# Scan rows stored in token order and gathered by inverse rank, in an eight-image convolution and scan kernel

## The chip, the cores and the metric

The kernel runs on one core of a Trainium2 chip, in one launch. The metric is the device time of that core in microseconds (us), lower being better. The profile is one execution of the program recorded by the hardware profiler. Its engines are called PE (TensorE, matrix products), DVE (VectorE), ACT (ScalarE), POOL (GpSimd) and SP (SyncE, which here only issues DMAs).

## The reference

Eight images of 512 channels and 32x32 = 1024 tokens pass four residual layers. Each layer works on the group-normalized input (`_gn`, 32 groups).

```python
x = x + _L0_conv_ref(_gn(x), ...)   # 5x5 local correlation, 1x1 convolution, relu
x = x + _L1_conv_ref(_gn(x), ...)   # the scan layer, below
x = x + _L2_conv_ref(_gn(x), ...)   # 1x1 convolution
x = x + _L3_conv_ref(_gn(x), ...)   # 1x1 convolution
```

The scan layer, cut to what matters here:

```python
xz = silu(in_proj_w @ x + in_proj_b)
x_ssm, res, gate = split(xz, 3)                    # 512 channels each
xf = silu(depthwise_conv3(x_ssm))                  # along the 1024 tokens
perm = _mobius_perm(mobius, H, W)                  # per head: argsort of a score of the token's place
x_h = _gather_last(xf.reshape(B, 2, 256, N), perm)
dbc = dbc_w @ xf + dbc_b                           # per head: dt, B (8), C (8)
dt, B_t, C_t = softplus(dbc[0]), dbc[1:9], dbc[9:17]   # all gathered by perm too
y_h = _selective_scan(x_h, dt, A, B_t, C_t, D)     # h = exp(dt*A)*h + dt*B*x ; y = C.h + D*x
y = _gather_last(y_h, argsort(perm))               # back to image order
y = y * silu(gate) + res
return silu(out_proj_w @ y + out_proj_b)
```

The permutation depends on the weights alone, so it is the same for all eight images. There are two heads, each with its own.

## The kernel before

Every engine has one hand-written program. `images` runs `image(m, z)` once for image 0, six times in a loop of two images a turn, and once for the last image (`last=True`). Engines meet only at semaphores: `wait(eng, name, m, n)` waits until the count called `name` has reached `n` for image `m`. The order of the work on an engine is the order in which the code is written; nothing reorders it.

In one image PE does, in this order: the 24 units of the input projection (`in_unit`, called in groups by `filler`), the transposes of the convolved channels to token rows (`tokens`), for each head the sums of dt (`scan_sums`), the factor transposes, the chunk matrices and the state increments (`scan_inner`), the scan output (`scan_y`), then the transposes of the outputs back to channels (`y_chunk(k, half)`) and the output projection (`out_part(u, k)`, eight units u of four products each), then the correlation of the next image (`gram_of`), layer 2, layer 0 of the next image, and layer 3. Products of the input projection are placed as filler between steps of the scan: nine units stand between the last `tokens` and `scan_sums(0)`, two follow `scan_sums(0)`, one follows `scan_sums(1)`, two follow `scan_inner(1)`, and one stands among the `out_part` calls.

The rows of the scan are kept in `rows4`, for each head and each chunk of 128 tokens: 256 channels of x (`DH`) and 17 further columns (dt, dt times B, and C), 273 float32 in all, or 1092 bytes a row. ACT writes the 256 columns (`tok_evac`, count `tok_ev`); DVE writes the 17 others in a chain that ends with the count `row_ready` (L1044). Then the rows are brought into scan order through DRAM (`d_scan`): POOL issues 16 indirect DMAs, each scattering 128 rows to the place given by `rank` (L416), and when those of a head have landed SP loads the head's rows back in one DMA (L337). DVE's `scan_masks(h)` waits for this load.

For each head DVE's `scan_factors` makes the arguments of three exponentials (`exponents`, L1194), ACT computes them (`scan_exp`, L608), and DVE multiplies weights in (L1202, L1204). ACT also computes the chunk decays `gam` (`scan_decays`, L603) and copies the transposed factors out of PSUM (`scan_factors` on ACT, L614 and L618); PE's chunk products wait for the third of these four copies. DVE's `scan_states` (L1233, L1236) runs the states from chunk to chunk, POOL's `diagonal` (L422) builds a mask matrix that it adds at its end. The outputs go to DRAM by SP (L341) and POOL gathers them back in image order (`gather`, L433).

In the last third of this stage DVE gates the eight half-chunks (`gated(n, k, half)`, L1066 and L1068), and PE's `out_part` calls wait for the counts `y_res` of these. The rows of the next image are loaded meanwhile (L347, four DMAs of 512 KB, issued when PE has finished the scan), and DVE takes their statistics for normalization (`input_stats`, L783 and L789, then `variance` and `bias`). ACT then normalizes (`normalize`, L508 and L511), DVE splits the result into two float16 parts (`split`, L829), and `gram_of` waits for the fourth split.

The ranks come from counting comparisons on DVE (`count_ranks`): head 0 before image 0, head 1 in image 0 between `row_ready` and `scan_masks(0)`.

## Time and profile before

| | us |
|---|---|
| median of 3 runs | 1976.46 (1974.46 to 1977.31) |
| the profiled execution, its own time | 1974.81 |
| its span | 1973.0 |
| PE busy | 1750.1, 89% of the span |
| DVE, ACT, POOL busy | 1090.8, 856.2, 414.6 |
| one image (from one image's first scatter to the next image's) | 228.8 |

The profile is read from the engine that is busy most: of PE's idle time one asks what ended it, and then why that work was late. The idle time of the other engines costs nothing by itself.

### The profile page before, as it was taken

The page shows a single profiled execution, that of the slowest core. Times are in us where ns is not written, and L with a number is a line of the kernel's source. Part 1 is how long each engine was busy: PE and PEld are TensorE (multiplying, and loading weights), DVE is VectorE, ACT ScalarE, POOL GpSimd, SP SyncE. Part 2 cuts the span into 40 slices and gives each one's busy share as a digit, 9 for nine tenths or more (in the row PEclk, how much of TensorE's full clock was granted, in tenths as well). Part 3 has the DMA queues.
Part 4 walks back from the last instruction along what each step waited for, and adds up shares of the span by engine and source line. Part 5 has one row for each costly group of instructions (what it writes and reads, how often), then busy time and mean ns, then how long its engine had stood idle before and what let it go on. Part 6 is the DMA issues. An engine that isn't in the chain of part 4 may idle for free.

```text
span 1973.0 us, 23517 instructions
## 1 busy us (share of the span) xinstructions
PE 1750.1 (89%) x8558; PEld 952.8 (48%) x8558; DVE 1090.8 (55%) x2115; ACT 856.2 (43%) x1045; POOL 414.6 (21%) x419
## 2 busy tenths in 40 slices
PE   0539799999899999999999988999999999999877
PEld 0315445455445454455554554454544554545533
DVE  4765657525765347545575256643475455653544
ACT  3335423554344534455334534445345543345331
POOL 0211230132210330113301321103301132113210
PEclk9869999999999999999999999999999999999988
DMA  6200231122211231013311221112310133112201
GB/s 232 56 1 24 90 107 36 43 69 84 78 25 44 91 128 25 27 46 98 104 36 43 89 90 53 24 44 92 128 29 29 42 98 102 36 43 92 67 19 43
DMA packets 120455, 128.61 MB, mean 65 GB/s; under 512 B 51715, under 2 KB 100931, under 8 KB 120078
## 3 DMA queue, kind: packets, MB, share of 16 engines
q1 hardware_dynamic: 105998, 90.58, 14.6%
q0 software_dynamic: 12288, 34.68, 5.3%
q10 hardware_dynamic: 2048, 1.76, 0.3%
q8 instruction: 72, 1.18, 0.3%
q14 instruction: 49, 0.40, 0.1%
HBM read 66.99 MB, written 60.01 MB: 64 GB/s over the span
## 4 chain that ended last, share of the span: by engine, by line
PE 55%; DVE 13%; issue 13%; ACT 10%; DMA 5%; POOL 3%; SPq 1%; DVEq 0%; ACTq 0%; POOLq 0%
PE bank L1276 53%; DMA rows<-d_scan 3%; POOL d_scan L416 3%; ACT work L511 2%; DVE bn L783 2%; ACT buf_a L508 2%; DVE gate L1066 1%; DMA d_scan<-rows,rank 1%; ACT work L543 1%; PE bank L1411 1%; ACT buf_b L622 1%; DVE gate L1068 1%; DMA w_out<-in_woutt 1%; SPq L293 1%; DVE x_even L1194 1%
## 5 line engine op out<-in xcount | busy, mean ns | idle before, releaser
L1276 PE MATMUL bank<-buf_a,win_hi 128*128 128x512 f16 x1536 | 460.4, 382 | 11.1 <-DVE buf_a L829 8.1
L1276 PE MATMUL bank<-buf_b,w_hi 128*128 128x512 f16 x1024 | 307.7, 382 | 18.3 <-DVE buf_b L829 17.4
L1276 PE MATMUL bank<-buf_a,win_lo 128*128 128x512 f16 x768 | 292.9, 381 | 0.0
L1276 PE MATMUL bank<-gate,w_out 128*128 128x512 f32 x512 | 231.6, 598 | 18.9 <-DVE gate L1068 18.9
L1276 PEld LDWEIGHTS bank<-buf_a,win_hi 128*128 128x128 f16 x1536 | 149.1, 98 | 200.0 <-issue 25.9
L416 POOL DMA_INDIRECT d_scan<-rows,rank x128 | 127.3, 994 | 356.6 <-DVE rows L1044 310.2
L1276 PE MATMUL bank<-buf_b,w_lo 128*128 128x512 f16 x512 | 195.6, 382 | 0.0
L554 ACT ACTIVATE res<-bank,par 128x512 f32<-128x512 f32 x64 | 48.9, 776 | 286.7 <-PE bank L1276 286.6
L1276 PEld LDWEIGHTS bank<-buf_b,w_hi 128*128 128x128 f16 x1024 | 100.2, 99 | 138.3 <-DVE buf_b L829 19.2
L1276 PEld LDWEIGHTS bank<-gate,w_out 128*128 128x128 f32 x512 | 92.9, 190 | 127.4 <-issue 95.4
L1276 PE MATMUL bank<-buf_a,w_hi 128*128 128x512 f16 x512 | 154.3, 383 | 0.0
L433 POOL DMA_INDIRECT rows<-d_y,rank x128 | 124.8, 975 | 107.3 <-DMA d_y<-buf_b 71.9
L371 POOL TENSOR_TENSOR st<-st,minus_half 128x4 f32<-128x4 f32 x32 | 33.1, 1034 | 492.0 <-DVE st L816 326.9
L1276 PE MATMUL bank<-buf_a 128*128 128x256 f16 (+1 forms) x768 | 95.0, 292 | 40.0 <-DVE buf_a L829 40.0
L1066 DVE TENSOR_TENSOR gate<-bank,gate 128x512 f32<-128x512 f32 x64 | 43.9, 687 | 155.4 <-PE bank L1513 155.4
L1276 PEld LDWEIGHTS bank<-buf_a,win_lo 128*128 128x128 f16 x768 | 75.6, 98 | 91.9 <-issue 2.2
L829 DVE TENSOR_TENSOR buf_b<-work,buf_b 128x1024 f16<-128x1024 f32 x64 | 78.3, 1223 | 60.6 <-ACT work L511 52.4
L1276 PEld LDWEIGHTS bank<-buf_a 128*128 128x128 f16 x768 | 79.6, 108 | 58.4 <-DVE buf_a L829 42.2
L829 DVE TENSOR_TENSOR buf_a<-work,buf_a 128x1024 f16<-128x1024 f32 x64 | 78.3, 1224 | 44.9 <-ACT work L511 44.9
L1276 PE MATMUL bank<-buf_a,w_lo 128*128 128x512 f16 x256 | 98.0, 383 | 0.0
L554 ACT ACTIVATE buf_b<-bank,par 128x512 f32<-128x512 f32 x64 | 49.7, 777 | 95.5 <-PE bank L1276 95.5
L1009 DVE TENSOR_SCALAR res<-buf_b,par 128x1024 f32<-128x1024 f32 x32 | 26.0, 813 | 108.9 <-ACT buf_b L554 108.9
(226 smaller groups left out, 2826.6 us busy)
## 6 DMA issues: line engine op xcount, KB each, us to landing
rows<-d_scan SPq DMA_DIRECT2D x16, 1092.0 KB, 5.8
d_y<-buf_b SPq DMA_DIRECT2D x64, 256.0 KB, 2.1
d_gram<-rows SPq DMA_DIRECT2D x32, 260.0 KB, 2.4
x_even<-in_x SPq DMA_DIRECT2D x16, 512.0 KB, 5.4
x_odd<-in_x SPq DMA_DIRECT2D x16, 512.0 KB, 5.3
out_x<-x_even SPq DMA_DIRECT2D x16, 512.0 KB, 3.0
out_x<-x_odd SPq DMA_DIRECT2D x16, 512.0 KB, 2.6
rows<-d_norm SPq DMA_DIRECT2D x8, 532.0 KB, 3.9
```

What stands on the lines that cost most here:

```text
L293: eng.dma_start(v, src[k * P:(k + 1) * P, :]).then_inc(s["w_in_" + name], 16)
L371: eng.tensor_tensor(st[g][:, :, 4], st[g][:, :, 3], minus_half.broadcast_to([P, KC]), ALU.pow).then_inc(s[f"gn_rstd{g}"], 1)
L416: eng.indirect_dma_start(d_scan[h], bass.IndirectOffsetOnAxis(ap=rank[:, h, t:t + 1], axis=0), rows4[:, h, t, :], None).then_inc(s[f"scatt ...
L433: eng.indirect_dma_start(ytok[h][:, t, :], None, d_y[h], bass.IndirectOffsetOnAxis(ap=rank[:, h, t:t + 1], axis=0)).then_inc(s[f"y_in{h}{2 ...
L508: act(gn_hi_of[g][:, k, :], x[:, k, :], ACT.Identity, bias=st[g][:, k, 5:6], scale=st[g][:, k, 4:5]).then_inc(s[f"gn_hi{g}"], 1)
L511: act(normed[:, k % 2, :], x[:, k, :], ACT.Identity, bias=st[g][:, k, 5:6], scale=st[g][:, k, 4:5]).then_inc(s[f"gn_norm{g}"], 1)
L554: act(dst, ps[in_bank[q]][:, :], ACT.Silu, bias=par[:, col:col + 1], scale=inv("in")).then_inc(s["in_evac"], 1)
L783: eng.bn_stats(bn[g][:, k, half, :], x[:, k, half * HALF:(half + 1) * HALF]).then_inc(s[f"gn_raw{g}"], 1)
L829: TT(gn_lo_of[g][:, k, :], normed[:, k % 2, :], gn_hi_of[g][:, k, :], ALU.subtract).then_inc(s[f"gn_split{g}"], 1)
L1009: TS(dst, src[:, 1:N + 1], w[1], par[:, BCONV + k:BCONV + k + 1], ALU.mult, ALU.add).then_inc(s["conv_mac"], 1)
L1066: TT(gate[:, k, c], ps[yt_bank[k][half]][:, :], gate[:, k, c], ALU.mult).then_inc(s["y_gate"], 1)
L1276: return eng.matmul(out, lhsT, rhs, start=start, stop=stop, skip_group_check=True, **kw)
```

## The change

The change has four parts.

1. **Transport of the scan rows.** The rows are now stored in token order by plain DMAs of SP, the 256 channel columns of a head as soon as ACT has written them (`x_store`), and the 17 others after `row_ready`, in pieces of 68 bytes. POOL then gathers them in scan order, eight indirect DMAs a head, with `order`, the inverse of `rank`. `order` is made once: POOL scatters the token numbers to `d_order` by `rank` (`order_out`), SP loads them (`order_in`) and POOL casts them to integers. For head 0 this happens before image 0, for head 1 within image 0, between the two heads' gathers.
2. **Scan order on ACT and DVE.** `scan_decays` comes after the exponentials of its head, on ACT; the units of filler that ACT evacuated between exponentials and factor copies come after the copies. DVE's `scan_factors` no longer waits for `fac_gam`; `scan_states` does, at its second chunk. The third set of exponent arguments is made after the first product.
3. **Gating.** On DVE `input_stats` of the next image stands before `gated(4)` in place of after `gated(5)`, and `variance` before `gated(6)`. PE's filler unit, `y_chunk(2, 0)` and `y_chunk(3, 0)`, the two products of unit 4 and `gn_sum` are placed anew.
4. **ACT after the gating.** The first `normalize` of the next image comes after three evacuations of output units in place of four.

The diff, cut to its core:

```diff
@@ SP
             def image(m, z, last=False):
                 first = is_first(m)
+                def x_store(h):
+
+                    wait(eng, "tok_ev", m, 2 * h + 2)
+                    eng.dma_start(d_scan[h].rearrange("(c p) r -> p c r", p=P)[:, :, 0:DH], rows4[:, h, :, 0:DH]).then_inc(s[f"x_stored{h}"], 16)
+
+                x_store(0)
+                wait(eng, "row_ready", m, 1)
                 for h in range(HEADS):
-                    wait(eng, f"scattered{h}", m, 16 * NT)
-                    eng.dma_start(rows4[:, h], d_scan[h].rearrange("(c p) r -> p c r", p=P)).then_inc(s[f"scanrows{h}"], 16)
+                    eng.dma_start(d_scan[h].rearrange("(c p) r -> p c r", p=P)[:, :, DH:ROW], rows4[:, h, :, DH:ROW]).then_inc(s[f"p_stored{h}"], 16)
+                x_store(1)
+                if first:
+                    order_in(1)
@@ POOL
-                wait(eng, "row_ready", m, 1)
-                wait(eng, "tok_ev", m, KC)
-                eng.nop(nofuse=True)
                 for h in range(HEADS):
+                    if first and h:
+                        order_out(h)
                     if first:
-                        eng.wait_ge(s["p_rank"], h + 1)
-                        eng.nop(nofuse=True)
-                    for t in range(NT):
-                        eng.indirect_dma_start(d_scan[h], bass.IndirectOffsetOnAxis(ap=rank[:, h, t:t + 1], axis=0),
-                                               rows4[:, h, t, :], None).then_inc(s[f"scattered{h}"], 16)
+                        eng.wait_ge(s[f"order_in{h}"], 16)
+                        eng.tensor_copy(order[:, h, :], order_f[:, h, :, 0]).then_inc(s["order_ev"], 1)
+                        eng.wait_ge(s["order_ev"], h + 1)
+                    wait(eng, f"x_stored{h}", m, 16)
+                    wait(eng, f"p_stored{h}", m, 16)
+                    eng.nop(nofuse=True)
+                    for c in range(NT):
+                        eng.indirect_dma_start(rows4[:, h, c, :], None, d_scan[h],
+                                               bass.IndirectOffsetOnAxis(ap=order[:, h, c:c + 1], axis=0)).then_inc(s[f"gathered{h}"], 16)
@@ ACT
-                scan_decays(0)
                 for n in range(3):
                     scan_exp(0, n)
+                scan_decays(0)
+                scan_factors(0)
                 filler(2)
-                scan_factors(0)
-                filler(1)
-
+
+                scan_exp(1, 0)
+                scan_exp(1, 1)
+                scan_y(0, 0)
+                scan_exp(1, 2)
+                scan_y(0, 1)
                 scan_decays(1)
-                scan_y(0, 0)
-                scan_exp(1, 0)
-                scan_y(0, 1)
-                scan_exp(1, 1)
                 scan_y(0, 2)
                 scan_y(0, 3)
-                scan_exp(1, 2)
                 scan_factors(1)
-                filler(2)
+                filler(3)
@@ DVE, scan_factors and scan_states
-                wait(eng, "fac_gam", m, h + 1)
...
+                    if c == 1:
+                        wait(eng, "fac_gam", m, h + 1)
@@ PE
+                filler(1)
                 out_part(3, 0)
                 out_part(3, 1)
-                wait(eng, "y_res", m, 4)
-                out_part(4, 0)
-                filler(1)
-                out_part(4, 1)
                 y_chunk(2, 0)
                 wait(eng, "in_evac", m, 24)
                 y_chunk(3, 0)
+                wait(eng, "y_res", m, 4)
+                out_part(4, 0)
+                out_part(4, 1)
+                if not last:
+                    gn_sum(m + 1, 0)
                 wait(eng, "y_res", m, 5)
```

The function `order_out(h)` is the loop of eight indirect DMAs of two columns of token numbers to `d_order[h]` after the wait for `p_rank`; `order_in(h)` is one DMA on SP after the wait for these eight.

**The scan of both heads on ACT.** The rows show ACT in image 0 from the last evacuation before the scan. `gam` are the decays, `x_odd` and `scan_tmp` from L608 (L640 in the changed kernel) the exponentials, `x_odd<-bank` the four factor copies, `res` the evacuated filler units, `buf_b` the scan output. Before:

```order
L603 ACT_TABLE_LOAD
L603 ACTIVATE gam<-bank,a_col 8x8
L608 ACTIVATE x_odd<-x_odd 128x1024 x2
L608 ACTIVATE scan_tmp<-scan_tmp 128x512
L554 ACT_TABLE_LOAD
L554 ACTIVATE res<-bank,par 128x512 x2
L614 ACTIVATE x_odd<-bank,cst 128x512 x2
L618 ACTIVATE x_odd<-bank 128x512 x2
L554 ACTIVATE res<-bank,par 128x512
```

The same place in the changed kernel:

```order
L640 ACT_TABLE_LOAD
L640 ACTIVATE x_odd<-x_odd 128x1024 x2
L640 ACTIVATE scan_tmp<-scan_tmp 128x512
L635 ACTIVATE gam<-bank,a_col 8x8
L646 ACTIVATE x_odd<-bank,cst 128x512 x2
L650 ACTIVATE x_odd<-bank 128x512 x2
L586 ACT_TABLE_LOAD
L586 ACTIVATE res<-bank,par 128x512 x2
```

A table load and two evacuations have moved from ahead of the four copies to behind them, and the decays from ahead of the exponentials to behind them.

**The gating on DVE.** The rows show DVE in image 0 from the fifth gated half-chunk; `st` and `bn` with `x_odd` are the statistics of image 1. Before:

```order
L1066 TENSOR_TENSOR gate<-bank,gate 128x512
L1068 TENSOR_TENSOR gate<-gate,res 128x512
L783 BN_STATS bn<-x_odd 128x6 x4
...
L803 TENSOR_TENSOR st<-st 128x4
L1066 TENSOR_TENSOR gate<-bank,gate 128x512
L1068 TENSOR_TENSOR gate<-gate,res 128x512
L809 COPY st<-bank 128x4x2
```

The same statistics in the changed kernel, from their first row:

```order
L815 BN_STATS bn<-x_odd 128x6 x4
...
L835 TENSOR_TENSOR st<-st 128x4
L1098 TENSOR_TENSOR gate<-bank,gate 128x512
L1100 TENSOR_TENSOR gate<-gate,res 128x512
L1098 TENSOR_TENSOR gate<-bank,gate 128x512
L1100 TENSOR_TENSOR gate<-gate,res 128x512
L841 COPY st<-bank 128x4x2
```

Four half-chunks are now gated ahead of the statistics in place of six, and two stand between them and `variance` (the COPY) in place of one.

## Rows read from the trace of the kernel before

**Rows 1.** Busy time of each engine in one image (us).

```profile
421.70:650.50 228.80, 215.89 (x1070) 118.21 (x1069) 126.52 (x240) 103.51 (x128) 49.87 (x51) 0.99 0.21 65
```

**Rows 2.** What PE waited for, whole span: us in total, times, longest.

```profile
PE bank L1276 <- DVE buf_a L829: 48.1, 12, 20.4
...
PE bank L1276 <- DVE gate L1068: 18.9, 30, 1.2
...
PE bank L1276 <- ACT x_even L618: 9.8, 8, 1.9
...
PE bank L1276 <- DVE scan_tmp L1179: 5.8, 8, 1.9
```

**Rows 3.** Timeline, image 2: scatter of head 0 (POOL), first masks (DVE).

```profile
650.54 1.06 POOL L416 DMA_INDIRECT d_scan<-rows,rank  x1 [37.12 <-DVE rows L1044]
...
659.51 0.96 POOL L416 DMA_INDIRECT d_scan<-rows,rank  x1 [0.30 <-issue]
...
668.57 0.29 DVE L1175 TENSOR_TENSOR mv<-rows,cst 128x128 f32<-128x128 f32 x1 [18.86 <-DMA rows<-d_scan]
```

**Rows 4.** DMA issues of the page: count, KB each, median us to landing.

```profile
d_y<-buf_b SPq DMA_DIRECT2D x64, 256.0 KB, 2.1
...
rows<-d_norm SPq DMA_DIRECT2D x8, 532.0 KB, 3.9
...
rows<-d_y,rank POOLq DMA_INDIRECT x128, 2.7
```

**Rows 5.** Timeline, image 2, head 0 of the scan, DVE and PE.

```profile
672.80 2.35 DVE L1194 TENSOR_TENSOR x_odd<-bank,amat 128x1024 f32<-128x1024 f32 x2 [3.00 <-ACT gam L603]
...
684.34 0.41 DVE L1233 COPY work<-bank 8x256 f32<-8x256 f32 x1 [0.82 <-PE bank L1276]
...
681.22 2.05 PE L1276 MATMUL bank<-x_odd 128*128 128x128 f32 x16 [1.92 <-ACT x_odd L618]
```

**Rows 6.** Timeline, image 2, head 1 of the scan, DVE and PE.

```profile
694.43 2.35 DVE L1194 TENSOR_TENSOR x_odd<-bank,amat 128x1024 f32<-128x1024 f32 x2 [5.29 <-issue]
...
697.38 0.67 PE L1276 MATMUL bank<-rows,work 128*128 128x256 f32 x2 [0.45 <-ACT buf_b L622]
```

**Rows 7.** Timeline, image 2, gating: PE, DVE, ACT; last line: landing of L347 at 722.8.

```profile
736.55 2.84 PE L1276 MATMUL bank<-gate,w_out 128*128 128x512 f32 x6 [1.16 <-DVE gate L1068]
...
746.80 11.43 PE L1276 MATMUL bank<-gate,w_out 128*128 128x512 f32 x26 [0.71 <-DVE gate L1068]
...
761.01 6.76 PE L1276 MATMUL bank<-buf_a 128*128 128x192 f16 x48 [2.79 <-DVE buf_a L829]
...
737.74 2.46 DVE L783 BATCH_NORM_STATS2 bn<-x_odd 128x6 f32<-128x512 f32 x4
...
743.49 0.69 DVE L1066 TENSOR_TENSOR gate<-bank,gate 128x512 f32<-128x512 f32 x1
...
748.16 1.23 ACT L508 ACTIVATE buf_a<-x_odd,st 128x1024 f16<-128x1024 f32 x1
...
DMA to landing us min/median/max: 5.8/6.2/6.7
```

**Rows 8.** Timeline, image 0: PE at `scan_sums(0)`; head 1's rank, last scatter, masks; PE's clock.

```profile
206.43 0.49 PE L1276 MATMUL bank<-mv,cst 128*128 128x128 f32 x2 [1.91 <-DVE scan_tmp L1179]
...
205.07 0.17 DVE L914 CAST rank<-rank_sum 128x8 int32<-128x8 f32 x1
...
215.83 0.96 POOL L416 DMA_INDIRECT d_scan<-rows,rank  x1 [0.30 <-issue]
...
224.17 0.29 DVE L1175 TENSOR_TENSOR mv<-rows,cst 128x128 f32<-128x128 f32 x1 [7.04 <-DMA rows<-d_scan]
...
225.00:230.00 5.00, 3.65 (x12) 1.65 (x13) 3.66 (x9) 0.00 (x0) 0.00 (x0) 0.66 0.00 0
```

**Rows 9.** Timeline before image 0: ranks of head 0, POOL's first residual addition.

```profile
107.75 0.17 DVE L914 CAST rank<-rank_sum 128x8 int32<-128x8 f32 x1
...
120.28 1.26 POOL L393 TENSOR_TENSOR x_even<-x_even,work 128x512 f32<-128x512 f32 x1 [25.27 <-ACT work L535]
```

More of the change, by code:

```diff
@@ L191, in build @@
         d_scan = [nc.dram_tensor(f"d_scan{h}", (N, ROW), F32, kind="Internal").ap() for h in range(HEADS)]
+        d_order = [nc.dram_tensor(f"d_order{h}", (N, 2), F32, kind="Internal").ap() for h in range(HEADS)]
         d_score = nc.dram_tensor("d_score", (P, HEADS * NT), F32, kind="Internal").ap()
@@ L393, in l0_adds, with order_out @@
                     eng.tensor_tensor(X[z][:, o, c], X[z][:, o, c], tmp[:, u % 3, :], ALU.add).then_inc(s["l0_add_pool"], 1)
+            def order_out(h):
+                eng.wait_ge(s["p_rank"], h + 1)
+                eng.nop(nofuse=True)
+                for t in range(NT):
+                    eng.indirect_dma_start(d_order[h], bass.IndirectOffsetOnAxis(ap=rank[:, h, t:t + 1], axis=0),
+                                           const("token")[:, 2 * t:2 * t + 2], None).then_inc(s[f"order_out{h}"], 16)
             def image(m, z, last=False):
@@ L645, in image @@
                 if not last:
-                    for u in range(4):
+                    for u in range(3):
                         out_evac(m, u)
                     normalize(m + 1, 0, 0, X[1 - z])
+                    out_evac(m, 3)
+                    normalize(m + 1, 0, 1, X[1 - z])
                     out_evac(m, 4)
-                    normalize(m + 1, 0, 1, X[1 - z])
                     normalize(m + 1, 0, 2, X[1 - z])
@@ L1076, in image @@
                 if not last:
-                    input_stats(m + 1, 1 - z)
+                    variance(m + 1, 0)
                 gated(6, 2, 1)
-                if not last:
-                    variance(m + 1, 0)
                 gated(7, 3, 1)
@@ L1169, in scan_masks @@
                 dt, _, cst_c = scan_columns(h)
[L1170 removed]
+                wait(eng, f"gathered{h}", m, 16 * NT)
                 wait(eng, "fac_mm", m, 2 * h)
@@ L1195, in exponents @@
                        a.broadcast_to([P, cols, S]), ALU.mult).then_inc(s["fac_arg"], 1)
-                for n in range(3):
-                    exponents(n)
+                exponents(0)
+                exponents(1)
                 p4 = pfac.rearrange("p (c g s) -> p c g s", c=NT, g=G)
@@ L1427, in scan_sums @@
                     wait(eng, "fac_mv", m, 4 * h + 4)
+                    if h:
+                        wait(eng, "fac_gam", m, 1)
                     r = rows4[:, h]
@@ L1539, in image @@
                 y_chunk(3, 0)
+                wait(eng, "y_res", m, 4)
+                out_part(4, 0)
+                out_part(4, 1)
+                if not last:
+                    gn_sum(m + 1, 0)
                 wait(eng, "y_res", m, 5)
@@ L1549, in image @@
                         y_chunk(2 + u, 1)
-                if not last:
-                    gn_sum(m + 1, 0)
                 wait(eng, "y_res", m, 7)
```

19 lines of the change are left out of this document (15 added, 4 removed).

## The prediction, on record before the changed kernel ran

> **What bounds the kernel now.** I read the busy time of one image first: PE is busy 215.89 of 228.80 us, at a granted clock of 0.99 [rows 1]. So PE sets the pace, and an edit of this kind can give back at most the 12.9 us of idle time in each image. Next comes the list of what PE waited for [rows 2], where the reader is to see four sums. DVE's splits (L829) cost 48.1 us in 12 waits, most of it ahead of image 0, but 2.79 of it stands in image 2 in front of the correlation [rows 7]. Waits for gated half-chunks (L1068) cost 18.9 us, about 2.5 an image. Waits for ACT's factor copies (L618) cost 9.8 us in the four images that have x_even there, so 2.45 an image: 1.92 in head 0 [rows 5] and, by difference, 0.53 in head 1. Waits for the first masks, which wait for the scan rows, cost 5.8 us in eight images [rows 2]. The last of these is small, and that is the reading that matters most for the title of the change: transport takes from 650.54, the first scatter, to 668.57, when DVE begins the masks [rows 3], 18 us, but nine filler units on PE cover nearly all of it. DVE's 18.86 us of idle time there costs nothing.
>
> **Transport, images 1 to 7.** Removed: 16 scatters and 2 loads. Added: 4 stores and 16 gathers. Both stores of x start before or beside the end of the 17-column chain; only `p_stored0` is on the path. No row stores 68-byte pieces. Its 1024 pieces land in 2.1 us if they cost no more than the output store with its 1024 pieces of 1 KB, and in 3.9 us if they cost as much as the load of 1024 pieces of 532 bytes [rows 4]; I take the middle, 3.0, since neither row is nearer. SP can issue the store about when POOL began to scatter, 650.54 less POOL's own delay, which comes back behind the landing; so the first gather starts at 650.5 + 3.0 = 653.5. Eight scatters took from 650.54 to the eighth start at 659.51, so 8.97 [rows 3]; eight gathers at the same pace reach the last start at 662.5, and it lands 2.7 us later [rows 4], at 665.2 (664.3 to 666.1 by the bounds; 669.2 if every landing were as slow as the longest one behind a 2 MB load, 6.7 [rows 7]). DVE's masks then start about 3 us sooner than 668.57. PE gains only the wait that it had: 5.8 us less image 0's 1.91 [rows 8], over seven images, 0.55 an image. Head 1's rows land some 10 us after head 0's, at 675.5, and are first read behind DVE's work of head 0, about 680: hidden by about 4.5 us of it.
>
> One rule speaks against this step. By the Trainium skill (DMA: Bandwidth & Descriptors, Specifications) a DMA needs pieces of at least 512 bytes for line rate, and below that the engine reads, modifies and writes. By that rule the packed store would take up to twice its 3.9 us; the head-0 rows would land at about 670 and the sum below would be some 12 us smaller.
>
> **The scan, images 1 to 7.** Head 0: DVE started its arguments at 672.80, 3.00 us of waiting that ended with the decays on ACT [rows 5]. Without that wait it starts with PE's sums, 0.6 us sooner. ACT no longer loads a table and evacuates two units ahead of the factor copies, so head 0 should look like head 1, where nothing stood ahead of them: idle 0.53 in place of 1.92 [rows 2, 5]. That would be 1.4 us. But the states then need DVE, which still has the arguments, the block products and head 1's masks ahead of the first state copy; that copy had 0.82 us of idle time before it [rows 5], plus 0.25 from the earlier start. I therefore count 0.75, DVE being late next. Head 1: DVE sat 5.29 us until `gam` [rows 6]; it now starts right behind the states of head 0, under PE's filler. ACT can then evacuate the first two outputs as PE finishes them, which removes the 0.45 wait [rows 6] and a smaller gap before it: 0.8. The waits for the fourth output and for the copies, 0.53, stay. Sum 0.55 + 0.75 + 0.8 = 2.1 an image, 14.7 in seven images. The moved filler evacuations lie behind the copies, where ACT idles for several us before PE asks for the banks: nothing.
>
> **Gating, images 0 to 6.** In times of image 2, all of it 2.1 sooner at first. The statistics took 743.49 - 737.74 = 5.75 us [rows 7] and now stand ahead of `gated(4)`. They need the next image: its last DMA was issued at 722.8 and landed up to 6.7 us later [rows 7], 729.5, so 727.4 now. They end at 733.15, two rows of gating take 1.4, and PE may go on at 734.65. Before it went on at 736.55, so at 734.45 with the first gain only: the statistics cost 0.2 here. But behind that point it is repaid. From 736.55 to 746.80 PE took 10.25 us, with waits of 0.71 and about 0.3 for `gated(7)` and `gated(6)` (2.5 an image less 1.16, 0.71 and the first gate's 0.4 [rows 2, 7]), with `gn_sum`, which now stands ahead of the wait where PE has time to spare, and with a slower restart behind the waits, 0.25 each by my estimate. The two gates no longer stand behind statistics, so 10.25 - 0.71 - 0.3 - 0.25 - 0.25 = 8.7 is left. The long row of output products starts at 743.35 in place of 746.80 and ends 11.43 later [rows 7], at 754.8. ACT's first `normalize` started at 748.16 and the correlation at 761.01, 12.85 later [rows 7]; `bias` is now ready at 740.5 and the third evacuation at 741.3, so the chain ends at 741.3 + 12.85 = 754.15, or 754.65 with the later places of the evacuations. It is just covered by PE, and the 2.79 wait goes too; without that cover, each us costs 7. The correlation starts at 754.8 in place of 761.01, 6.2 sooner, of which 2.1 is the scan's: 4.0 from gating, 28 in seven images. Image 7 has no statistics; it loses only the first of these waits, about 1.1.
>
> **Image 0.** `order_out(0)` is eight scatters behind rank 0 at 107.9, the last done by about 118.7, before POOL's first addition at 120.28 [rows 9]: hidden, with 1.6 us of cover, and one us for each one beyond. Head 1 is not hidden. Before: rank at 205.2, last scatter started 215.83, load, masks at 224.17 [rows 8]. Now the last scatter lands at 218.5; the load of order takes 2.1 to 3.9 (3.0); POOL's cast and its semaphore some 1.0 (an estimate: more than POOL's 0.30 between two issues [rows 3], less than one whole output gather's landing, 2.7); eight gathers 8.97 and the landing 2.7. That is 234.2, 10 us later (9 to 12), and PE waits for it in the states. Behind the shorter wait of before the granted clock was 0.66 over 5 us [rows 8], a loss of 1.7 us; I take 1.3 more for the longer one, between nothing and the same again. The scan's later 0.8 is gained here too. POOL's mask matrix of head 0 moves behind the gathers, to 235, and is still there before the states end. Cost 10.6 + 1.3 - 0.8 = 11.1.
>
> **Sum.** -14.7 - 28 - 1.1 + 11.1 = -32.7, against the profiled execution's own 1974.81: 1942.1. Its span is 1.8 us shorter than that time, and the median of the runs is 1.65 above it, within 0.1%; I predict 1942.
>
> **Rivals.** *Late gathers.* If 68-byte stores are slow, or gathers land late beside the 1 MB store of head 1 that now shares their engines, PE waits again at `scan_sums(0)`. PE needs the landing by about 668, half a us before DVE's 668.57 [rows 3]; a landing at 670.7 costs 2.7 x 7 = 19, so 1961. For it: the bound of 669.2 above. Against: the pace of POOL, 1.27 us for 140 KB, leaves the DMA engines room. *Gating gives less.* The statistics stand exactly on the path to `gated(4)`; if the load of the next image lands 2 us later, beside gathers of head 1, 14 us go, 1956. *More than forecast.* The landing 6.7 is the slowest seen in that place; with one of 5.2 the statistics cost nothing, and image 0 may lose 9: about 1934. *Slower than before.* The gain of the two stages is 6.1 an image and image 0's loss is 11.1, so it breaks even when head 0's rows are (14.7 + 28 + 1.1 - 11.1) / 7 = 4.7 us later than PE needs them, at 672.7. That takes a gather pace of 2.2 us in place of 1.27, as it would be if the DMA engines and not POOL set it. At 2.4 us the rows land at 675, and the time is about 1988. Scatter rows kept POOL's pace, and the gathers of the outputs did too, so I give it little. *No change* is the same mechanism near its point, or the change of order doing nothing while image 0 pays.
>
> **Chances.** Forecast 0.52; more than forecast 0.13; late gathers 0.14; less gating 0.11; slower 0.07; no change 0.03. The likeliest gives 1942. Its own terms move by 1 us an image in either direction (7) and 2 in image 0, so 1933 to 1951; the range that leaves out no more than 2 in 10 takes in both middling rivals, 1928 to 1964. A measurement of this kernel tells a change of about 0.2%, 4 us, from none. Faster by more: 0.89 by the cases, less a little for what I did not think of, 0.88; same 0.04; slower 0.08.
>
> **What would show it.** In the profile after: no wait for the masks at `scan_sums(0)` in images 1 to 7; 0.5 in place of 1.92 before head 0's chunk products, with a new wait of about 0.6 at the states; DVE's 5.29 gone; a wait for the gate of 1 to 1.5 us an image and no longer 2.5; none for the split before the correlation; an image every 222.7 us; and in image 0 a wait of about 16 us in the states. It is wrong if the masks of head 0 start later than 668.3 in image 2's times, if DVE begins the statistics later than 2 us before PE ends its filler work, or if the correlation still waits.

## The result, and the profile of the changed kernel

The changed kernel takes 1927.73 us (median of 8 runs, 1923.98 to 1932.46), the kernel before 1976.49 us beside it (8 runs, 1974.46 to 1979.47): a ratio of 0.9753, with a 95% interval of 0.9741 to 0.9765. It is faster, by 48.8 us. Forecast were 1942 with a range from 1928, so the median lies 0.27 us below the range: the direction was right, the size too small. The profiled execution of the changed kernel took 1932.33 us, the second longest of its runs, with a span of 1930.5; against the profiled execution of before it is 42.5 us shorter. What follows takes those 42.5 us apart.

First one image, from the first `y_chunk` of image 2 to that of image 3: 220.8 us in place of the 228.8 of [rows 1], where 222.7 were forecast (the same stretch behind images 1, 3 and 5 takes 222.9 to 223.6, for a reason that comes below; columns: window, its length, then busy time of PE, PEld, DVE, ACT and POOL, the granted clock, the DMA share and GB/s).

```profile
718.24:939.04 220.80, 213.49 (x1069) 117.46 (x1070) 126.78 (x240) 104.16 (x127) 49.80 (x51) 1.00 0.24 67
```

PE's busy time fell too, from 215.89 to 213.49, for the same matmuls. A wait that is removed can't do that; a clock can: at the lower of its two levels, 1.2 in place of 2.4 GHz, the same matmuls take longer. The list of what PE waited for, over the whole span (total, times, longest), answers to [rows 2]:

```profile
PE bank L1310 <- DVE buf_a L861: 31.6, 12, 21.1
...
PE bank L1310 <- DVE st L835: 20.0, 7, 6.8
PE bank L1310 <- DVE work L1270: 19.3, 13, 14.7
...
PE bank L1310 <- DVE gate L1100: 9.9, 15, 1.0
...
PE bank L1310 <- ACT x_even L650: 4.3, 8, 0.5
```

The splits fell from 48.1 to 31.6 us, the gates from 18.9 to 9.9, the factor copies from 9.8 to 4.3 (in the images that hold them in `x_even`; those with `x_odd` have the same two numbers). `st`, the statistics, rose from 17.3 to 20.0, which the odd images below explain, and `work`, the states, rose from 6.8 to 19.3, of which 14.7 is one wait, in image 0. The masks, 5.8 us in eight waits before, are left in image 0 alone.

The scan of image 2, POOL, DVE and PE (start, length, engine, line and operation; in brackets the idle time before it and what ended it), answers to [rows 3, 5]:

```profile
654.60 1.02 POOL L446 DMA_INDIRECT rows<-d_scan,order  x1 [41.15 <-DMA d_scan<-rows]
...
663.43 0.95 POOL L446 DMA_INDIRECT rows<-d_scan,order  x1 [0.30 <-issue]
...
666.28 0.29 DVE L1207 TENSOR_TENSOR mv<-rows,cst 128x128 f32<-128x128 f32 x1 [16.53 <-DMA rows<-d_scan,order]
...
679.37 2.05 PE L1310 MATMUL bank<-x_odd 128*128 128x128 f32 x16 [0.53 <-ACT x_odd L650]
683.71 1.61 PE L1310 MATMUL bank<-rows,x_odd 128*8 128x256 f32 x6 [0.46 <-DVE work L1270]
```

DVE waits 16.53 us for the rows where it waited 18.86, so they come 2.3 us sooner against its own work; PE waits 0.53 for the copies in place of 1.92, and 0.46 at the states, where it had waited 0.21. The landings of the two stores of 68-byte pieces in this image are next (min, median, max):

```profile
DMA to landing us min/median/max: 4.1/4.7/5.4
```

The forecast took 3.0, between 2.1 and 3.9. They took 4.1 (head 0's, the one on the path) and 5.4 (head 1's), with the 1 MB store of head 1 issued right behind them.

Now the gating. In image 2 (PE), answering to [rows 7]:

```profile
734.45 2.84 PE L1310 MATMUL bank<-gate,w_out 128*128 128x512 f32 x6 [1.03 <-DVE gate L1100]
...
738.86 15.62 PE L1310 MATMUL bank<-gate,w_out 128*128 128x512 f32 x36
754.79 5.09 PE L1310 MATMUL bank<-buf_a 128*128 128x192 f16 x48 [0.31 <-DVE buf_a L861]
```

One gate wait is left, the other is gone, and the wait before the correlation is 0.31 in place of 2.79. The row to stop at is the last: the same 48 matmuls take 5.09 us where they took 6.76. The granted clock of the correlation's first 5 us, ahead of image 1 in the kernel before, then ahead of image 3 in the changed kernel, says why:

```profile
303.47:308.47 5.00, 5.00 (x34) 3.96 (x35) 4.00 (x13) 0.00 (x0) 0.00 (x0) 0.66 0.00 0
```
```profile
754.79:759.79 5.00, 5.00 (x50) 4.61 (x51) 4.08 (x13) 0.41 (x1) 0.00 (x0) 1.00 0.01 3
```

PE is busy throughout both windows; in the first it runs part of the time at 1.2 GHz and gets through 34 matmuls, in the second at 2.4 GHz and gets through 50. In the kernel before, this stood at all seven correlations, and once more in the scan of image 5, behind the wait of 1.92 us for the factor copies. I call each such stretch at 1.2 GHz a fall of the clock.

Images 1, 3 and 5 are another case. The gating of image 1, DVE and PE:

```profile
504.72 2.47 DVE L815 BATCH_NORM_STATS2 bn<-x_even 128x6 f32<-128x512 f32 x4 [3.43 <-DMA x_even<-in_x]
```
```profile
510.59 0.39 PE L1310 MATMUL bank<-st,cst 128*128 128x8 f32 x2 [0.83 <-DVE st L835]
512.01 4.54 PE L1310 MATMUL bank<-gate,w_out 128*128 128x512 f32 x6 [1.03 <-DVE gate L1100]
...
956.41 4.50 PE L1310 MATMUL bank<-gate,w_out 128*128 128x512 f32 x6 [1.03 <-DVE gate L1100]
...
1399.79 4.54 PE L1310 MATMUL bank<-gate,w_out 128*128 128x512 f32 x6 [1.03 <-DVE gate L1100]
```

DVE waits 3.43 us for the next image; PE then waits 0.83 and 1.03, and the six products take 4.54 us in place of 2.84, in images 3 and 5 (the last two rows) as in image 1. Over 509.05:514.05 the granted clock is 0.86, over the next 5 us 0.80. The four loads of image 1 land between 4.3 and 7.5 us after their issue, and the statistics wait for the last of them:

```profile
DMA to landing us min/median/max: 4.3/5.6/7.5
```

In images 1, 3 and 5 this last landing comes 9.3 to 10.1 us after the image's first `y_chunk`, in the even ones 8.4 to 8.9. The statistics wait for it in every image; only behind the later ones does PE wait for them too, and only there does the clock fall.

Image 0, PE and DVE, answers to [rows 8]:

```profile
207.35 0.49 PE L1310 MATMUL bank<-mv,cst 128*128 128x128 f32 x2 [1.91 <-DVE scan_tmp L1211]
...
237.62 2.73 PE L1310 MATMUL bank<-rows,x_odd 128*8 128x256 f32 x6 [14.72 <-DVE work L1270]
```
```profile
235.41 0.29 DVE L1207 TENSOR_TENSOR mv<-rows,cst 128x128 f32<-128x128 f32 x1 [16.75 <-DMA rows<-d_scan,order]
```

The masks of head 1 start at 235.41 (forecast 234.2, before 224.17) and PE waits 14.72 us in the states.

**The account.** I call clock loss what PE loses by the falls: half of its busy time at 1.2 GHz, added up from the first `y_chunk` of image 0 to that of image 7. One fall costs 1.7 us, as the window of 0.66 above (5.00 x 0.34) and the six products (4.54 - 2.84) both show. The kernel before has eight falls there, 13.7 us in all; the changed kernel has three, 5.1 us, all in the gating of images 1, 3 and 5.

| part, in the two profiled executions | forecast | measured |
|---|---|---|
| scan and transport, images 1 to 7, without clock loss | -14.7 | -19.5 |
| gating, images 0 to 6, without clock loss | -28.0 | -24.7 |
| image 7's gating | -1.1 | -1.0 |
| image 0, up to its first `y_chunk` | +11.1 | +11.3 |
| clock loss, 13.7 to 5.1 | 0 | -8.6 |
| sum | -32.7 | -42.5 |

The stage lengths come from the starts of `y_chunk` and of the correlation in each image: their sum over images 0 to 6 falls from 281.7 to 262.1 for gating and from 1323.2 to 1290.0 for the rest, and the clock loss of each is taken out.

### The profile page after: what moved, and what is told of

Same layout as the page of the kernel before. It is cut to its first block, busy times and chain, and to the rows that moved or that the text cites. A ratio compares the mean times of both kernels' runs of the same rounds, so it can differ in the third digit from the quotient of the medians.

```text
span 1930.5 us, 23583 instructions
## 1 busy us (share of the span) xinstructions
PE 1736.3 (90%) x8558; PEld 950.1 (49%) x8558; DVE 1091.9 (57%) x2115; ACT 859.8 (45%) x1045; POOL 429.0 (22%) x437
## 4 chain that ended last, share of the span: by engine, by line
PE 61%; DVE 13%; issue 10%; ACT 9%; DMA 4%; SPq 2%; POOL 1%; DVEq 0%; POOLq 0%; ACTq 0%
PE bank L1310 59%; ACT buf_a L540 2%; ACT work L543 2%; DVE bn L815 2%; DMA x_odd<-in_x 1%; DMA x_even<-in_x 1%; ACT work L575 1%; ACT rows L599 1%; PE bank L1445 1%; DVE gate L1098 1%; DMA w_out<-in_woutt 1%; DVE mv L1208 1%; SPq L297 1%; DVE wmax L782 1%; DVE buf_a L861 1%
## 5 line engine op out<-in xcount | busy, mean ns | idle before, releaser
L1310 PE MATMUL bank<-buf_a,win_hi 128*128 128x512 f16 x1536 | 460.3, 382 | 11.1 <-DVE buf_a L861 8.2
L446 POOL DMA_INDIRECT rows<-d_scan,order x128 | 123.1, 962 | 378.8 <-DMA d_scan<-rows 342.7
L1310 PE MATMUL bank<-buf_a 128*128 128x256 f16 (+1 forms) x768 | 82.7, 269 | 23.4 <-DVE buf_a L861 23.4
L575 ACT ACTIVATE work<-bank,par 128x512 f32<-128x512 f32 x64 | 43.6, 682 | 106.8 <-PE bank L1310 106.8
L1310 PEld LDWEIGHTS bank<-buf_a 128*128 128x128 f16 x768 | 73.1, 100 | 36.1 <-DVE buf_a L861 28.1
```

What stands on the lines that cost most here:

```text
L446: eng.indirect_dma_start(rows4[:, h, c, :], None, d_scan[h], bass.IndirectOffsetOnAxis(ap=order[:, h, c:c + 1], axis=0)).then_inc(s[f"gath ...
L575: act(tmp[:, u % 3, :], ps[out_bank[u]][:, :], ACT.Silu, bias=par[:, BOUT + o:BOUT + o + 1]).then_inc(s["out_evac"], 1)
L1310: return eng.matmul(out, lhsT, rhs, start=start, stop=stop, skip_group_check=True, **kw)
```

## The experiments

Theory after the result: the waits that went had a low clock behind them, which the forecast did not price. Rival: the sum of many small waits in PE's queue that no row names.

**e1: the clock by itself.** The kernel before, with 26 small products into an unused corner of a bank ahead of the correlation.

```diff
                     wait(eng, "out_evac", m, 5)
+                    for n in range(26):
+                        mm(ps[7][:, 384:512], w_hi["L2"][:, n % KC, 0:P],
+                           w_hi["L3"][:, n % KC, 0:P], True, True)
                     gram_of(m + 1, lambda: gn_sum(m, 2))
```

> The kernel before, with 26 products of 128 columns whose result nothing reads put between the last output product and the correlation, where PE waits 2.79 us for DVE's fourth split in seven images. Theory A (the clock): the first half of the correlation took 6.76 us before and 5.09 us after because PE had stood still ahead of it and its granted clock was 0.75 there, 1.00 after. Kept busy through the same wait, it should take about 5.1 us with a granted clock of 1.00, and the time should fall by 7 x 1.67 = 11.7 us, to about 1965, ratio 0.994, although nothing waits less. Rival B (what shares the time with the correlation): it was slower because DVE's splits, statistics and ACT's work stand differently beside it. Then 6.7 us stay, and the time stays within 2 us of before, or rises by what the 26 products overshoot the wait.

Measured: 1974.65 us (10 runs), ratio 0.9990 [0.9978, 1.0001]. The products cover half of the wait, and the correlation is at full speed in all seven images:

```profile
988.35 5.09 PE L1276 MATMUL bank<-buf_a 128*128 128x192 f16 x48 [1.34 <-DVE buf_a L829]
```

But the time hardly moved. I first took the masks for the reason: PE reached them sooner and waited 12.3 us for them in place of 5.8. Half of the answer is another row, 147 us behind this correlation, in the scan of image 4, where PE had always waited 1.92 us for ACT's factor copies:

```profile
1133.35:1138.35 5.00, 3.08 (x23) 2.84 (x22) 4.86 (x9) 3.91 (x7) 1.96 (x1) 0.87 0.00 0
1138.35:1143.35 5.00, 4.79 (x22) 2.70 (x21) 2.49 (x7) 0.00 (x0) 0.00 (x0) 0.79 0.00 0
```

The clock now falls there, in three of seven images, and once behind a wait of 2.26 us for the masks: four falls, 6.8 us. The sum closes: of the 13.7 us that were lost 6.8 are still lost and 6.5 went to the masks, which leaves 0.4, and the seven stretches from a correlation to the next first `y_chunk` are 0.5 us shorter in all.

**e2 to e4: the parts alone.** e2 is part 1 (transport), e3 part 2 (scan order), e4 parts 3 and 4 (gating and ACT's order), each with its pieces of the diff of the change and the rest as before. A line or two of each:

```diff
# e2, POOL
-                        eng.indirect_dma_start(d_scan[h], bass.IndirectOffsetOnAxis(ap=rank[:, h, t:t + 1], axis=0),
-                                               rows4[:, h, t, :], None).then_inc(s[f"scattered{h}"], 16)
+                        eng.indirect_dma_start(rows4[:, h, c, :], None, d_scan[h],
+                                               bass.IndirectOffsetOnAxis(ap=order[:, h, c:c + 1], axis=0)).then_inc(s[f"gathered{h}"], 16)
# e3, ACT and DVE
-                    wait(eng, "fac_mm", m, 2 * h + 2)
+                    wait(eng, "fac_arg", m, 3 * h + 3)
...
-                wait(eng, "fac_gam", m, h + 1)
# e4, DVE
+                if not last:
+                    input_stats(m + 1, 1 - z)
                 gated(4, 2, 0)
                 gated(5, 3, 0)
                 if not last:
-                    input_stats(m + 1, 1 - z)
+                    variance(m + 1, 0)
```

> Part 1 alone: rows stored in token order and gathered; the orders of ACT, DVE and PE as before. By the sum of the prediction it loses 11.9 in image 0 and gains 0.55 x 7 = 3.9: 8 us slower than before, about 1984, ratio 1.004. A rival that gives the transport a part of the 48 us gained would have it at or below 1976. The masks of head 0 should start 2 to 3 us sooner, with PE's wait at the sums gone in images 1 to 7, and about 16 us of waiting in the states of image 0.

> Part 2 alone: the scan order of ACT and DVE. Predicted 0.75 + 0.8 = 1.55 an image, 12 us in eight images: 1964, ratio 0.994. The trace of the changed kernel showed 2.5 an image from correlation to output transposes with 0.55 of it transport's, so 2.0 an image and 16 us by that reading: 1960. If the scan order only works with the sooner rows, under 6 us.

> Parts 3 and 4 alone: statistics ahead of the second half of the gating, PE's order there, and the sooner first normalization. Predicted 4.0 in each of seven images and 1.1 in the last: 29 us without the clock, 1947. With the clock of the correlation (1.67 in seven images) 41 us, less about 2.6 in the three odd images, where the changed kernel waited longer for the next image's load and restarted slowly: 33 us, about 1943, ratio 0.983. If most of the 48 us is the interplay of the parts, under 20.

Measured: e2 1976.9 us (10 runs), ratio 1.0001 [0.9990, 1.0011]; e3 1954.12 (4 runs), 0.9892 [0.9871, 0.9913]; e4 1949.48 (4 runs), 0.9864 [0.9848, 0.9881]. So the gathers, which name the change, are worth nothing by themselves: what they give the later images (12.3 us in the profiled execution, of which 6.8 are clock and 5.5 are transport), image 0 takes (13.8). The clock loss in their profiles is 6.8, 3.4 and 8.5 us, against 13.7. e3, which got 10.3 us of the clock back, is faster than the 1960 to 1964 that I expected; e4, where I had expected 1943, got back only 5.2. In e3, which does not touch the correlation, five of the seven slow correlations are gone. The correlations of images 2, 3 and 4 in e3, PE:

```profile
528.48 5.09 PE L1277 MATMUL bank<-buf_a 128*128 128x192 f16 x48 [2.80 <-DVE buf_a L828]
...
753.62 5.09 PE L1277 MATMUL bank<-buf_a 128*128 128x192 f16 x48 [2.79 <-DVE buf_a L828]
...
980.33 6.76 PE L1277 MATMUL bank<-buf_a 128*128 128x192 f16 x48 [2.79 <-DVE buf_a L828]
```

The same wait of 2.79 us, as in the kernel before, stands ahead of fast ones and a slow one. Nor do the other waits of the image decide it: ahead of the correlations at 528.48, 980.33 and 1433.58 all waits over 0.15 us of the last 60 us are the same to 0.01 us, and the first of these is fast, the other two slow. In e4, which has taken that wait away, the clock falls in the scan of three images behind the 1.92 us wait, and twice in gating. A fall thus belongs to no single wait. Its place moves when other waits change, but no run here settles what decides it between two equal images.

**e5: the transport with e1's products.** The test of the masks: with the rows sooner, PE does not wait for them.

> The kernel before with the transport of the changed one (part 1 alone, which alone gave 0) and the 26 small products ahead of the correlation (which alone gave 2.4 us of the 11.7 that the faster correlation freed). Theory: the 11.7 us were swallowed by the wait for the rows of head 0, which rose to 12.3 us there; with the transport 2.5 us sooner that wait stays under 2 us in all, and most of the 11.7 is seen: 1964 to 1968, ratio 0.994 to 0.996. Rival: the freed time goes back elsewhere (a lower clock later in the image): 1972 to 1977, and the wait for the masks small all the same.

Measured: 1974.78 us (10 runs), ratio 0.9988 [0.9979, 0.9998]. The forecast from the masks failed, the rival held: PE waits for no mask outside image 0, yet only 2 us are gained over e2. The clock loss is the same as in e2, 6.8 us: the falls have moved to the 1.92 us wait, in four images (two windows of the scan of image 5):

```profile
1371.42:1376.42 5.00, 3.08 (x20) 2.35 (x19) 4.38 (x8) 2.61 (x5) 1.96 (x1) 0.86 0.00 0
1376.42:1381.42 5.00, 4.70 (x19) 1.78 (x18) 2.92 (x7) 0.00 (x0) 0.00 (x0) 0.80 0.00 0
```

**e10 and e11: both waits covered.** e10 is e5, e11 is e1, each with the same 26 products also here:

```diff
+                    if h == 0:
+                        for n in range(26):
+                            mm(ps[7][:, 384:512], w_hi["L2"][:, n % KC, 0:P],
+                               w_hi["L3"][:, n % KC, 0:P], True, True)
                     for half in range(2):
                         wait(eng, "fac_ptq", m, 4 * h + (3 if half == 0 else 4))
```

> The kernel before with the new transport and 26 small products at two places: ahead of the correlation (as in e5) and ahead of head 0's chunk products, where PE waits 1.92 us for ACT's copies. Theory: the clock fell in each image at one of these two waits, and products at the first alone moved the fall to the second (5.1 us lost in all, by the trace of e5); with both covered no clock below 1.00 is left in images 0 to 6 and the time is 5 us under e5: 1968 to 1971. Rival: the fall moves once more, to another place of the image, and the time is that of e5, 1975.

> The kernel before with the same products at the same two places, its transport unchanged. Theory: no low clock in images 0 to 6, so the 13.6 us lost by the trace of before are free, but PE now arrives sooner at the masks and waits there for some 6.5 us of it as in e1: 1969 to 1972. Rival: as for the other kernel, 1975.

Measured: e10 1967.28 us (4 runs), ratio 0.9941 [0.9920, 0.9963]; e11 1964.81 (4 runs), 0.9931 [0.9910, 0.9951]. From the first `y_chunk` of image 0 on, neither has a clock loss left. The same place in e10, and in e11's trace the copies' wait:

```profile
1364.71:1369.71 5.00, 4.53 (x47) 3.57 (x44) 4.18 (x8) 2.25 (x5) 1.96 (x1) 1.00 0.01 3
```
```profile
1366.09 2.05 PE L1276 MATMUL bank<-x_even 128*128 128x128 f32 x16 [0.47 <-ACT x_even L618]
```

e11 is the kernel before with 52 products an image whose results nobody reads, and it is 12.5 us faster. It does more work and nothing else sooner. (Between the profiled executions the difference is 8.4: in that of e11 the first `y_chunk` of image 0 comes 3.7 us later, within the spread of other runs with the old transport, 262.5 to 268.3.) That prices the term that was missing: 13.7 us of clock loss, 12.5 us of time. e11's waits for the masks are 7.5 us, not 12.3, so the masks swallowed less than I expected, and the time is below my 1969 to 1972. The sum closes here too: 13.7 less the 1.7 more for the masks is 12.0, and the seven stretches from a correlation to the next first `y_chunk` are 11.9 us shorter. e10 lies 7.5 us under e5, where I had expected 5 by a clock loss that I had read too small; by its trace 6.8 were to be had, and those seven stretches are 6.5 us shorter.

**e6: ACT's normalize steps as before** (part 4 undone in the changed kernel).

```diff
-                    for u in range(3):
+                    for u in range(4):
                         out_evac(m, u)
                     normalize(m + 1, 0, 0, X[1 - z])
-                    out_evac(m, 3)
-                    normalize(m + 1, 0, 1, X[1 - z])
                     out_evac(m, 4)
+                    normalize(m + 1, 0, 1, X[1 - z])
```

> The changed kernel with ACT's normalize steps where they stood before (behind four evacuations and behind five). Theory: ACT's chain ends 0.5 to 1.2 us later, PE waits 0.8 to 1.5 us ahead of the correlation in place of 0.3, the clock there stays at 1.00 as with the 1.33 us wait of the first experiment, and the time is 4 to 8 us longer, 1931 to 1936. Rival: the wait is enough for the clock to fall to about 0.75 again, 1.67 us more an image: 1943 to 1948. Second rival: the step does nothing, 1927.

Measured: 1936.32 us (three runs, 1935.44 to 1939.78), ratio 0.9794 [0.9770, 0.9817], 8.6 us over the changed kernel. A fourth run took 5715.76 us, for a reason that nothing on record shows, and is in neither number. The wait before the correlation is 1.46 in place of 0.31, and the clock there stays 1.00:

```profile
538.98 5.09 PE L1309 MATMUL bank<-buf_a 128*128 128x192 f16 x48 [1.46 <-DVE buf_a L860]
```

Seven times 1.15 is 8.1 of the 8.6 us, just above the 4 to 8 that I had expected, and the rival, a low clock at the correlation, is out; it falls once, in the gating of image 1. The place of two ACT instructions is worth 1.15 us an image, since nothing covers that chain any more: the forecast had it end 0.15 us before PE arrives (754.65 against 754.8) and said that each us without that cover costs 7.

**e7: one semaphore for each load.** The statistics of a chunk wait for that chunk alone.

```diff
# SP
                     for k in range(KC):
-                        eng.dma_start(X[1 - z][:, k, :], d["x"][bass.ds(m + 1, 1), k * P:(k + 1) * P, :].rearrange("a p n -> (a p) n")).then_inc(s["x_in"], 16)
+                        eng.dma_start(X[1 - z][:, k, :], d["x"][bass.ds(m + 1, 1), k * P:(k + 1) * P, :].rearrange("a p n -> (a p) n")).then_inc(s[landed[k]], 16)
# DVE
-                wait(eng, "x_in", m, per["x_in"])
+                if is_first(m):
+                    wait(eng, "x_in", m, per["x_in"])
                 for k in range(KC):
+                    if not is_first(m):
+                        eng.wait_ge(s[('x_in', 'w_in_in', 'w_in_L2', 'w_in_L3')[k]], 16 * KC + m * 16)
                     stats(m, 0, k, 0, X[z])
```

> The changed kernel with one semaphore for each of the four loads of the next image, so that the statistics begin with the first that has landed. Theory: in odd images the statistics wait 3.43 us for the last landing and PE then waits 0.83 and 1.03 and runs three products in 4.54 us in place of 2.84; with the first landing they start 1 to 2 us sooner, the odd images' stage is about 36.5 like the even ones: 7 to 9 us gained, 1919 to 1921. Rival: the four loads land together, since each is spread over all DMA engines, and nothing is gained: 1927.

Measured: 1915.04 us (1914.34 to 1918.19), ratio 0.9694 [0.9674, 0.9714], 12.7 us under the changed kernel; I had expected 7 to 9. Image 1, DVE and PE, at the place shown above:

```profile
498.99 2.46 DVE L817 BATCH_NORM_STATS2 bn<-x_even 128x6 f32<-128x512 f32 x4
```
```profile
507.37 0.28 PE L1315 MATMUL bank<-st,cst 128*128 128x8 f32 x2
507.51 2.82 PE L1315 MATMUL bank<-gate,w_out 128*128 128x512 f32 x6
```

`landed` is the list of the four names in the last line but one. Neither row waits any more. Every image's gating is now 34.9 us, where the changed kernel had 36.0 to 36.6 in even images and 38.7 to 39.4 in odd ones, and no clock loss is left. I had counted the odd images only; the even ones give 1.1 to 1.6 us each as well, with the 1.03 us gate wait. Between the two profiled executions this makes 17.5 us, more than the 12.7 of the medians, as that of the changed kernel is 4.6 above its median.

**e8: image 0 as before for head 1.** In image 0 alone, head 1's rows are scattered by rank and loaded; the token order of head 1 is scattered behind them, and its load and cast come after the stores of the outputs.

```diff
+                    if first and h:
...
+                        for t in range(NT):
+                            eng.indirect_dma_start(d_scan[1], bass.IndirectOffsetOnAxis(ap=rank[:, 1, t:t + 1], axis=0),
+                                                   rows4[:, 1, t, :], None).then_inc(s["scattered1"], 16)
+                        order_out(1)
+                        break
...
                 gather(1)
+                if first:
+                    cast(1)
```

> The changed kernel, but image 0 sends the rows of head 1 as the kernel before did (scattered by rank, loaded in one piece); the token order of head 1 is written behind those scatters, loaded behind the stores of the outputs and used from image 1 on. Theory: PE's wait in the states of image 0 falls from about 16 to about 6 us and the clock behind it comes back: 10 us gained, 1917 to 1919. Rival: POOL's eight scatters of the order and its cast now stand ahead of the mask matrix of head 0 and of the output gathers, which come later by up to 10 us, and half of it is lost again: 1922.

Measured: 1924.77 us, ratio 0.9742 [0.9722, 0.9762]. The intervals of this run and of the changed kernel overlap, so no gain is shown by the times. By the traces the first `y_chunk` comes at 270.1 in place of 274.65, 4.5 of the 10 us that I had expected, and the masks of head 1 show where part went:

```profile
228.66 0.29 DVE L1233 TENSOR_TENSOR mv<-rows,cst 128x128 f32<-128x128 f32 x1 [10.20 <-DMA rows<-d_scan]
...
229.07 2.56 DVE L1235 TENSOR_TENSOR mv<-rows,cst 128x64 f32<-128x64 f32 x1
```
```profile
229.56 1.98 POOL L471 TENSOR_TENSOR work<-md,cst 128x1024 f32<-128x1024 f32 x1
```

The rows come 6.75 us sooner, not 10. Then one multiplication, 0.22 us long in the changed kernel, takes 2.56 and ends with POOL's mask matrix, which ran from 229.56 to 231.54. The rival was half right: POOL's queue had been pushed into DVE's way.

This trace shows one thing more. Its gating is that of the changed kernel, yet there is no fall in it and the gating takes 6.5 us less over images 0 to 6. In images 2 to 6 the last load lands 7.9 to 8.6 us after the first `y_chunk`, in images 0 and 1 after 9.9 and 9.3. So which images get a late load, and a fall behind it, differs from one execution to the next of the same gating code.

**e9: e7 and e8 together.**

> The changed kernel with both of the edits tried apart: one semaphore for each of the four loads of the next image (1915.0 alone) and image 0's head 1 by the old way (4.5 us sooner in its trace). Theory: they touch different places, so 1915.0 - 4.5 = 1910 to 1912, no low clock in any image. Rival: POOL's order scatters of head 1 delay something in image 1 and nothing is added: 1915.

Measured: 1909.74 us (4 runs, 1909.05 to 1910.94), ratio 0.9655 [0.9635, 0.9676]: faster than both kernels, 18 us under the changed one, with no clock loss from the first `y_chunk` of image 0 on.

## Why the prediction missed

*What was right.* The plan of the stages held. PE stayed the bound; the first masks left the path of images 1 to 7; the 1.92 us became 0.53, with a longer wait at the states (0.46 in place of 0.21; a new one of 0.6 was forecast); the second gate wait went. The correlation still waits 0.31 us, where none was forecast. Image 0 cost 11.3 us where 11.1 were forecast, image 7 gave 1.0. In other runs with the old transport the first `y_chunk` of image 0 starts anywhere from 262.5 to 268.3, with the new one from 273.7 to 277.6, so the exact agreement owes something to luck. So does it inside the sum: ahead of that `y_chunk` the clock loss rose by 2.8 us (1.6 to 4.4) where 1.3 were charged, and the sum counts 10.6 for rows that its own times bring 10.0 later, without a word on the other 0.6. The transport alone gives and takes nearly the same, as e2 shows.

*The step that failed* is the one on the wait before the correlation. "It is just covered by PE, and the 2.79 wait goes too": I took the wait out, and the slow matmuls behind it were never a term. They had stood in [rows 7] with 6.76 us for 48 matmuls of 192 columns, 141 ns each, behind the largest wait of the image, and I never asked for the granted clock of those 7 us, although the same prediction read a clock of 0.66 behind a wait in image 0 [rows 8] and charged 1.3 us for it. The mean of 0.99 over the image [rows 1] hides it: 1.7 us in 228.8 are 0.7%. With this term, 13.7 - 5.1 = 8.6 us, the forecast of 1942.1 becomes 1933.5, against 1932.33 of the profiled execution. That e11 wins 12.5 us with products alone shows the term to be real and nearly its full size.

*Two terms were mis-sized and work against each other.* Gating gave 24.7 in place of 28: about 3.9 in the even images, near the 4.0 forecast, and 3.0 in odd ones, where the load lands later. This was the rival of less gating, in half of the images; e7 shows that the wait for the last of four landings was all of it. The scan gave 19.5 in place of 14.7. Without clock loss, e2 gives 0.8 an image (0.55 forecast) and e3 1.7 (1.55 forecast), and all parts together 2.8, 2.2 us in seven images beyond their sum. Half of that is a wait: with the order changed alone PE comes sooner to the rows, and its wait for the masks rises from 5.8 to 6.9 us in e3. The other 1.1 us stay open.

*The rest of the distance*, from 42.5 between the profiled executions to 48.8 between medians, is 4.6 us by which the profiled execution of the changed kernel is above its median and 1.7 us by which that of the kernel before is below its own. These 4.6 us are no step of the prediction, and they are part of why the median came out just under 1928. The runs of the changed kernel differ by 8.5 us, e7's by 3.9. Late loads that come in some executions and not in others, as in e8's trace, would make such a spread, and it shrinks when nothing waits for them; more than that was not shown.

*Late gathers and the rule of 512 bytes.* The stores on the path landed in 3.9 to 4.4 us over the eight images, in place of 3.0. The rows were still in time, since PE's filler covers them. By the Trainium skill (DMA: Bandwidth & Descriptors, Specifications) pieces under 512 bytes are below line rate, with a read and a write back; the prediction's estimate from it was up to 7.8 us. The trace does not bear that estimate out: 3.9 to 4.4 is at or a little above the 3.9 of the 532-byte pieces [rows 4], and far from double.

## What to carry to other kernels

When a wait goes, look at the instructions behind it too: divide a group's time by its count, compare it with the same form elsewhere, and read the granted clock there and not over the whole image. Here, covering one wait only handed the low clock to the next one (e1, e5), and the price came back when the last was covered too; cheap products in PE's gaps are the test of it. A step that waits for several loads and uses them one after another should have a semaphore for each before anything is reordered around it.

## What the runs showed of the hardware

**The low clock moves.** Before: seven falls behind a 2.8 us wait, one behind 1.9. With the first wait cut to 1.3 (e1): none there, three behind the 1.9 that had been harmless in the same images, one behind 2.3. With the second cut to 0.5 and the first untouched (e3): two of seven behind the 2.8. With both cut (e10, e11): none. The Trainium skill (TensorE: Matmul & The Clock Gate, HAM oscillation) tells of waits that recur in each tile and bring the low clock with each; the trace of the kernel before agrees, with a fall at seven of seven correlations and 1.7 us lost at each; e3 does not, with falls behind two of seven equal waits. Here the place of a fall also changed with the other waits of the image.

**DVE stood still beside POOL.** In images 1 to 7 of both kernels one DVE multiplication of 128x128 takes 2.05 to 2.08 us where its like takes 0.28, while POOL multiplies its 128x1024 mask matrix. Image 2 of the changed kernel:

```profile
679.81 0.28 DVE L1207 TENSOR_TENSOR mv<-rows,cst 128x128 f32<-128x128 f32 x1
680.01 2.07 DVE L1208 TENSOR_TENSOR mv<-rows,cst 128x128 f32<-128x128 f32 x1
```
```profile
679.98 1.96 POOL L452 TENSOR_TENSOR work<-md,cst 128x1024 f32<-128x1024 f32 x1 [5.40 <-DVE md L1251]
```

By the Trainium skill (SBUF — State Buffer, SBUF: two separate sides) the two engines share a pair of ports, which one holds for a whole instruction; these rows agree, down to DVE's end 0.14 us behind POOL's. The row of e8 (2.56 in place of 0.22) shows the same end, but there DVE's recorded start is 0.49 us ahead of POOL's, so it does not show who came first. The 1.8 us stand right ahead of the states, for which PE waits 0.46 in this image. No run leaves this collision out; by these rows that would bring the wait back to the 0.21 of head 1's states, an estimate of 1.8 us in seven images.

**One landing of four.** Four loads of 512 KB, issued within 1.6 us, land 4.3 to 7.5 us after their own issue (image 1 of the changed kernel), so the first is there 4.8 us before the last; using each as it lands was worth 12.7 us over seven images.
